# Two-layer graph attention on one core: reordered first iteration, reordered last layer norm, and one program block for both passes

## What was changed

- First iteration: the masks and the adjacency loads of the next graph stand 8 slots earlier; the eight folding products stand in eight slots in place of one; the reduction of the parameters stands in the last iteration; the scaled high part of graph 1's values is written by four ScalarE operations per tile straight into float16 and the low part by four VectorE operations, where the values were scaled in place, copied once and subtracted once.
- Squares: one ScalarE square over 512 columns per tile in place of two over 256, in slots 13, 15, ..., 27; the bounds of layer 1 are taken in slot 29, outside the chain of logits.
- Layer 2's spreading product and what follows it stand one slot later.
- Last layer norm: the moments of a block stand before the shift of the block before it; ScalarE normalises all blocks but the last.
- The two passes share one program block and their semaphores; the general pass stands in a branch behind the split one.

```diff
-    L_PARAMETERS = 3 * T + 2
+    L_PARAMETERS = S1 + 3
+    L_NORMS1 = tuple(range(T + 5, 3 * T + 5, 2))
+    L_BOUNDS1 = S1 - 3
...
+            def adj_slots(i):
+                return tuple(L - T for L in L_ADJ) if first(i, 1) else L_ADJ
+            def in_place(b):
+                return split and not first(b, 2)
             def mask_slot(i, s):
                 if first(i, 0):
                     return s + 2
+                if first(i, 1):
+                    return 3 * T + s
                 return S1 - 1 + s
...
-                        if l1 and l2 and L == L_CHAIN2 + 3:
+                        if l1 and l2 and L == L_CHAIN2 + 4:
                             spread_A2(i)
...
-                        for k in range(2):
-                            act.wait_ge(norms1_ready, 2 * (b * T + n) + k)
-                            nc.scalar.activation(squares[:], raw1[:, n, k * D:(k + 1) * D], ACT.Square, scale=1.0 / VSCALE,
-                                                 accum_out=norms[:, k, n:n + 1]).then_inc(norms1_ready, 1)
+                        act.wait_ge(norms1_ready, b * T + n)
+                        nc.scalar.activation(squares[:], raw1[:, n, :], ACT.Square, scale=1.0 / VSCALE,
+                                             accum_out=norms[:, 0, n:n + 1]).then_inc(norms1_ready, 1)
...
-                    dst = of_head if split else v1[:, n, :, 0:F]
+                    dst = of_head if in_place(b) else v1s[:, n, :, 0, 0:F] if split else v1[:, n, :, 0:F]
                     for q in range(H):
                         last = nc.scalar.activation(dst[:, q, :], of_head[:, q, :], ACT.Copy, scale=E1[:, n, q:q + 1])
-                    if not split:
+                    if not in_place(b):
                         last.then_inc(v1_hi, 1)
                         return
...
+                    if not in_place(b):
+                        for q in range(H):
+                            last = nc.vector.scalar_tensor_tensor(out=v1s[:, n, q, 1, 0:F], in0=raw1[:, n, q * F:(q + 1) * F],
+                                                                  scalar=E1[:, n, q:q + 1], in1=v1s[:, n, q, 0, 0:F],
+                                                                  op0=ALU.mult, op1=ALU.subtract)
+                        last.then_inc(v1_lo, 1)
+                        return
...
-                        if split and first(i, 1) and l1 and L == L_PARAMETERS:
+                        if split and ends(i) and L == L_PARAMETERS:
                             take_parameters()
-                        if split and first(i, 1) and l1 and L == L_FOLD2:
-                            fold2()
+                        if split and first(i, 1) and l1 and 0 <= L - L_FOLD2 < FC * 2:
+                            fold2(L - L_FOLD2)
...
-                            finish_last(blocks2(i, L - S1 - 1))
+                            d = L - S1 - 1
+                            moments_last(blocks2(i, d))
+                            if d == L_TOGETHER:
+                                shift_last(range(L_TOGETHER))
+                            elif d > L_TOGETHER:
+                                shift_last((d - 1,))
+                            if d == T - 1:
+                                normalise_last(d)
...
-        for split in (True, False):
-            semaphores = []
-            with ExitStack() as pass_ctx:
-                one_pass(split, pass_ctx, semaphores)
-
-            nc.clear_and_free_semaphores(semaphores)
-            nc.all_engine_barrier()
+        def both_passes(engine, k):
+            split_pass[k](engine)
+            engine.wait_ge(semaphores["verdict_ready"], 1)
+            in_bounds = engine.value_load(verdict[0:1, 0:1], min_val=0, max_val=1)
+            with engine.If(in_bounds == 0):
...
+                general_pass[k](engine)
+            if k == 0:
+                wait_for_stores(engine)
...
+        nc.clear_and_free_semaphores([*semaphores.values(), pass_ended, pass_cleared, pass_started])
+        nc.all_engine_barrier()
```

More of the change, by code:

```diff
@@ L21 @@
 SPLIT_LARGE = 6e4
-SPLIT_SMALL = 16.0
+SPLIT_SMALL = (32.0, 16.0)
 G_FLOOR = -0.85
@@ L154, in build_gat @@
         rden2 = sb("rden2", [P, 4])
-        squares = sb("squares", [P, D], F16)
-        norms = sb("norms", [P, 3, T])
+        squares = sb("squares", [P, HF], F16)
+        norms = sb("norms", [P, 2, T])
         extremes = sb("extremes", [P, 2, 2])
@@ L173, in build_gat, with one_pass @@
         last_shift = sb("last_shift", [P, T])
-        def one_pass(split, pass_ctx, semaphores):
+        def one_pass(split, semaphores):
             def sem(name):
-                semaphores.append(nc.alloc_semaphore(f"{name}_{'split' if split else 'general'}"))
-                return semaphores[-1]
+                if name not in semaphores:
+                    semaphores[name] = nc.alloc_semaphore(name)
+                return semaphores[name]
             params1_loaded = sem("params1_loaded")
@@ L251, in one_pass @@
             holds_turned = sem("holds_turned")
+            verdict_ready = sem("verdict_ready")
             amax2_ready = sem("amax2_ready")
@@ L343, in closes, with turn_of @@
                 return isinstance(i, int) and i == B
+            def turn_of(d):
+                return max(0, d - L_TOGETHER + 1)
             def agg2_bank(i, d):
@@ L391, in run, with sync_program @@
                 body(B, 0)
[L393 to L405, removed]
+            def sync_program(sp):
                 def load_x(b, n, i):
@@ L434, in store_y @@
                 def store_y(b, d):
-                    if closes(b + 1) and d >= L_TOGETHER:
-                        hold(sp, last_normalised, d - L_TOGETHER + 1)
+                    if closes(b + 1) and d == T - 1:
+                        hold(sp, last_normalised, 1)
                     else:
@@ L452, in body @@
                             load_x(i + 2, L_X.index(L), i)
-                        if nxt and L in L_ADJ and not first(i, 0):
-                            load_adj(i + 1, L_ADJ.index(L), i)
+                        if nxt and not first(i, 0) and L in adj_slots(i):
+                            load_adj(i + 1, adj_slots(i).index(L), i)
                         if ends(i) and L == L_LAST_RESIDUALS:
@@ L520, in program, with tensor_program @@
                     run(sp, body)
[L521 to L527, removed]
+                program()
+            def tensor_program(pe):
                 def turn_w1():
@@ L717, in body @@
                             turn_amax2(i)
-                        if l1 and l2 and L == L_CHAIN2 + 3:
+                        if l1 and l2 and L == L_CHAIN2 + 4:
                             spread_A2(i)
-                        if split and closes(i) and L == S1 + 6:
+                        if split and closes(i) and L == S1 + 5:
                             turn_holds()
@@ L760, in program, with scalar_program @@
                     run(pe, body)
-                when_needed(pe, program)
-            @block.scalar
-            def _(act):
+                program()
+            def scalar_program(act):
                 def normalise1(i, m):
@@ L835, in take_norms1 @@
                         act.wait_ge(v1_raw, b * T + n + 1)
-                        if first(b, 2) and not first(b, 1) and n == 0:
-                            act.wait_ge(bounds1_taken, 5 + 1)
-                        for k in range(2):
-                            act.wait_ge(norms1_ready, 2 * (b * T + n) + k)
-                            nc.scalar.activation(squares[:], raw1[:, n, k * D:(k + 1) * D], ACT.Square, scale=1.0 / VSCALE,
-                                                 accum_out=norms[:, k, n:n + 1]).then_inc(norms1_ready, 1)
+                        if n == 0 and not first(b, 1):
+                            act.wait_ge(bounds1_taken, 5 * b + 1)
+                        act.wait_ge(norms1_ready, b * T + n)
+                        nc.scalar.activation(squares[:], raw1[:, n, :], ACT.Square, scale=1.0 / VSCALE,
+                                             accum_out=norms[:, 0, n:n + 1]).then_inc(norms1_ready, 1)
                 def finish_first(q):
@@ L914, in copy_raw2 @@
                     if split:
-                        nc.scalar.activation(squares[:, 0:D], bank[:, 0:D], ACT.Square, accum_out=norms[:, 2, n:n + 1])
+                        nc.scalar.activation(squares[:, 0:D], bank[:, 0:D], ACT.Square, accum_out=norms[:, 1, n:n + 1])
                     nc.scalar.mul(raw2[:, n, :], bank[:, 0:V2W], VSCALE).then_inc(v2_raw, 1)
@@ L933, in body @@
                                 copy_raw2(i, n)
-                        if l1 and l2 and L == L_CHAIN2 + 5:
+                        if l1 and l2 and L == L_CHAIN2 + 6:
                             exponents2(i)
@@ L955, in body @@
                             nc.scalar.copy(grow1[:], misc_ps[0:H * T, 2 * P:3 * P]).then_inc(grow1_ready, 1)
-                        if closes(i) and L < L_TOGETHER:
```

(102 more changed lines are left out.)

13 lines of the change are left out of this document (5 added, 8 removed).

## The program it belongs to

```python
mask = (adj > 0) | jnp.eye(N, dtype=bool)[None]
# gat_layer(x, mask, W, a_src, a_dst, bias, concat):
xl = (x @ W).reshape(B, N, H, F)
asrc = jnp.einsum('bnhf,hf->bnh', xl, a_src)
adst = jnp.einsum('bnhf,hf->bnh', xl, a_dst)
e = jax.nn.leaky_relu(asrc[:, :, None, :] + adst[:, None, :, :], NEG_SLOPE)
e = jnp.where(mask[..., None], e, NEG_INF)
attn = jax.nn.softmax(e, axis=1)
out = jnp.einsum('bsdh,bshf->bdhf', attn, xl)   # heads joined in layer 1, their mean in layer 2
# the whole:
h = jax.nn.elu(gat_layer(x, mask, W1, att_src1, att_dst1, b1, concat=True))    # H = 4, F = 128
h = gat_layer(h, mask, W2, att_src2, att_dst2, b2, concat=False)               # H = 1, F = 256
x = _layernorm(x + h)
```

## Where the time went without the edit

| what | value |
|---|---|
| median of three runs | 873.12 us |
| the profiled execution's own time | 873.53 us |
| its span | 871.6 us |
| TensorE, VectorE, ScalarE, GpSimd busy in the span | 800.5, 712.6, 565.8, 167.6 us |
| 80 to 148 us: TensorE, VectorE, ScalarE busy, of 68 us | 56.50, 50.66, 48.16 us |
| 148 to 750 us: TensorE busy, of 602 us | 582.36 us |
| 850 to 860 us: TensorE, VectorE busy, of 10 us | 5.21, 6.41 us |
| 860 to 872 us: TensorE, VectorE busy, of 12 us | 0.00, 0.66 us |

### Profiler output for the unedited kernel

The page is one execution under the profiler, slowest core; times in us unless marked ns, Lnnn a source line. Parts: engine busy times, 40 slices in busy tenths (PEclk is TensorE's granted clock), DMA queues, the critical chain, the costliest instruction groups (busy, mean ns, idle before and its releaser), DMA issues.

```text
span 871.6 us, 24721 instructions
## 1 busy us (share of the span) xinstructions
PE 800.5 (92%) x9449; PEld 733.9 (84%) x9449; DVE 712.6 (82%) x1562; ACT 565.8 (65%) x1800; POOL 167.6 (19%) x235
## 2 busy tenths in 40 slices
PE   6769879999999999999999999999999999999992
PEld 5569868998898988988898988989889888989882
DVE  4796759789887988879887989969887898996493
ACT  4757576876758675785758766686658857554411
POOL 0000000011620137001540116101450006211321
PEclk9789999999999999999999999999999999999997
DMA  8211240234121341333222341314324141230011
GB/s 270 88 55 38 105 146 26 81 128 159 50 87 56 129 158 56 105 124 122 79 69 86 122 159 56 109 52 149 120 78 138 50 140 62 93 110 2 14 38 53
DMA packets 45007, 81.94 MB, mean 94 GB/s; under 512 B 5520, under 2 KB 31824, under 8 KB 44880
## 3 DMA queue, kind: packets, MB, share of 16 engines
q1 hardware_dynamic: 44880, 80.27, 28.1%
HBM read 71.70 MB, written 8.55 MB: 92 GB/s over the span
## 4 chain that ended last, share of the span: by engine, by line
PE 51%; DVE 25%; ACT 8%; issue 8%; POOL 4%; DMA 2%; SPq 1%; POOLq 0%; ACTq 0%; DVEq 0%
PE pair_ps L615 10%; PE acc L649 9%; PE acc L651 9%; PE acc L650 9%; DVE p L1075 7%; DVE p L1066 7%; PE pair_ps L591 4%; PE misc_ps L591 4%; PE htr_ps L599 2%; POOL rstd L993 2%; DVE hT L1088 2%; PE pair_ps L565 2%; ACT z L782 1%; POOL rstd L991 1%; DVE v L1275 1%
## 5 line engine op out<-in xcount | busy, mean ns | idle before, releaser
L649 PE MATMUL acc<-v,p 128*128 128x129 f16 (+1 forms) x2528 | 497.9, 232 | 8.1 <-DVE v L1265 3.7
L651 PE MATMUL acc<-v,p 128*128 128x129 f16 (+1 forms) x2528 | 497.6, 231 | 0.0
L650 PE MATMUL acc<-v,p 128*128 128x129 f16 (+1 forms) x2528 | 497.3, 230 | 0.0
L1066 DVE SCALAR_TENSOR_TENSOR p<-G,ug,mask 128x1024 f32<-128x1024 f32 x248 | 316.7, 1278 | 0.0
L649 PEld LDWEIGHTS acc<-v,p 128*128 128x128 f16 x2528 | 250.0, 99 | 17.7 <-DVE v L1265 5.6
L650 PEld LDWEIGHTS acc<-v,p 128*128 128x128 f16 x2528 | 249.0, 99 | 14.1
L651 PEld LDWEIGHTS acc<-v,p 128*128 128x128 f16 x2528 | 247.3, 98 | 6.6
L1000 POOL TENSOR_TENSOR y<-y,bias 128x256 f32<-128x256 f32 x48 | 49.0, 1025 | 422.2 <-DMA y<-in_x_dram 421.2
L771 ACT ACTIVATE z<-acc,rden 128x128 f32<-128x128 f32 x256 | 90.7, 365 | 60.8 <-DVE rden L1080 60.6
L615 PE MATMUL pair_ps<-w,hT 128*128 128x258 f32 x512 | 122.9, 386 | 7.8 <-DVE hT L1088 6.5
L615 PEld LDWEIGHTS pair_ps<-w,hT 128*128 128x128 f32 x512 | 94.2, 192 | 22.6 <-DVE hT L1088 8.7
(11 more groups left out here) (166 smaller groups left out, 1061.7 us busy)
## 6 DMA issues: line engine op xcount, KB each, us to landing
adj<-in_adj_dram SPq DMA_DIRECT2D x64, 512.0 KB, 4.9
G<-g_rows SPq DMA_DIRECT2D x38, 512.0 KB, 4.0
x_t<-in_x_dram SPq DMA_DIRECT2D x64, 128.0 KB, 2.1
y<-in_x_dram SPq DMA_DIRECT2D x48, 128.0 KB, 4.3
out_dram<-y SPq DMA_DIRECT2D x48, 128.0 KB, 1.7
raw<-in_x_dram SPq DMA_DIRECT2D x16, 128.0 KB, 3.4
out_dram<-raw SPq DMA_DIRECT2D x16, 128.0 KB, 1.7
hT<-in_L_gnn_W_dram SPq DMA_DIRECT2D x2, 256.0 KB
```

What stands on the lines that cost most here:

```text
L649: nc.tensor.matmul(dst, p_hi, v_lo, start=(s == 0), stop=False)
L650: nc.tensor.matmul(dst, p_hi, v_hi, start=False, stop=False)
L651: return nc.tensor.matmul(dst, p_lo, v_hi, start=False, stop=(s == T - 1))
L1066: nc.vector.scalar_tensor_tensor(out=p[:, (par + u) % 2, s, :], in0=pair_ps[:] if in_psum else G1[:, u % 2, :], scalar=ug1[:, par, 0, s * ...
```

## Timing with the edit

New time over old: 0.9829, so faster.

The changed kernel takes 857.94 us (median of four executions, 856.85 to 859.83) where the kernel before takes 872.90 us beside it; the ratio is 0.9829, 95% interval 0.9810 to 0.9848. The profiled execution is the slowest of the four, 859.83 us, so stages are compared within the traces, and medians with medians.

A forecast was written before the change was run, and what follows sets the result against it. TensorE was taken to set the time over most of the run (busy in 97% from 148 to 750 us); 3 + 2.5 + 7 + 3 = 15.5 us off 873.1 gave 857.6 us, range 851 to 865.

The forecast's parts named there:

- First iteration: Between 80 and 148 us, TensorE idle for 11.5 us: reduction moved, folding spread, ScalarE's second pass dropped, masks earlier; 7 us gained.
- moves to a stretch near the end where VectorE was idle: The reduction over the weights, 2.27 us in the first iteration's chain, goes to idle VectorE time; part of the 7 us.
- The middle: Later spreading removes 2.4 us of row-maximum waits, one square per tile part of the 3.8 us behind xT; 3 us.
- The order of the last layer norm: At the end, VectorE starts the next block's moments during GpSimd's power, ScalarE normalises all but the last; 3 us off.
- One program block: Behind the last store issue, one of two program blocks, rounds of clearing semaphores and barriers goes; 2.5 us.
- The way to the other side: Masks and folding crowd VectorE in slots 24 to 31, ScalarE's copies 3 us late per later iteration; 877 us, slower 0.03.

## Review

### Why the prediction was right

The main cause of the gain is that two lumps of VectorE work in the first iteration no longer hold up TensorE. With the folding products in one slot again and the reduction of the parameters behind them, the first denominator of the next iteration came 6.6 us later (143.25 against 136.62 us), TensorE waited 4.3 us in one piece, and its clock then fell to a mean of 0.59 in the following 3.4 us. Measured against a kernel that has no reduction ahead of the last elu either, this part is worth 6.2 us (861.43 against 855.25 us); the whole change brought 15.0 us, with the loss at its last elu taken off. It was measured with the masks in their new slots, among the lumps, where the wait is longer than in the kernel before (4.3 against 3.4 us); the folding and the reduction were not parted from each other.

The forecast of 857.6 us was met by 857.94 us, but that its total came out so near is luck in part: one term gained nothing at the place where it was to gain, two gains came from waits and times that the sum had not counted, and a cost of about 4 us was left out. Here the lead is the time by which the changed kernel is ahead of the kernel before at the same instruction of their traces. Term by term:

- **First iteration, 7 us foreseen, 6.9 to 7.4 us found.** The size was right, the division wrong. It was credited to four things alike: the reduction moved away, the folding spread, ScalarE's second pass dropped, masks ahead of time. By the traces the first two carry most of it: with them put back the first denominator of the next iteration came 6.6 us later, with the masks and the scaling in place put back 1.15 us. The median of that second kernel was 3.7 us higher (861.63 us, from 857.80 to 862.30), which its trace does not explain, so the share of the other two stays open between 0.6 and 3.7 us. What the division missed is the price of a lump: not its own length, but the wait and, where it follows, the stretch at half clock behind it.
- **The reduction "moves to a stretch near the end where VectorE was idle".** This step failed. VectorE was idle for 6.6 us there, but behind the last elu of layer 1, on whose output TensorE's next product waits, and the reduction was put ahead of it. The elu came 2.3 us later, TensorE waited 2.8 us for it and then ran 3.3 us at half clock; the lead fell from 10.9 to 6.7 us in that iteration. Put behind the elu, in the same slot, the kernel took 855.25 us, 2.7 us less. A free stretch was read as free for the whole slot; which instruction of the slot releases the waiting engine was not asked.
- **The middle, 3 us foreseen, 4.0 us found, but not where it was sought.** The largest part, 2.4 us of TensorE's waits for the row maximum that a later spreading product was to remove, brought nothing there. Those waits are gone, but the instruction behind them, the transposition of the normalised product z, starts 3.68 us behind the iteration's first denominator in both kernels, as ScalarE makes z only behind a normalisation that waits for GpSimd. The two waits together went from 5.1 to 7.1 us, since the spreading product (0.38 us) no longer fills part of the gap. In each variant of the changed kernel that was run, the one with the squares in their old slots too, the wait for z is as long (6.7 to 7.4 us). The wait behind xT fell by 1.9 of 3.8 us, as forecast; and 3.7 us of waits for the projection's copies, which the sum had not counted, went too. With the square back in its old slots 1.9 us of the copies' waits came back and 2.3 us of the 4.0 were lost.
- **The order of the last layer norm, 3 us foreseen, 3.3 us found.** With the old order back, the last normalisation ended 6.13 us behind the last product in place of 2.84. In the time it is 2.35 us.
- **One program block, 2.5 us foreseen, 4 us found.** With two blocks the tail behind the last normalisation was 10.4 us in place of 6.3, and the kernel 3.0 us slower. The estimate had no row for a branch over the whole general pass: in the kernel before TensorE's branch alone took 4.21 us, 865.79 to 870.00 us, while no engine had work. In the changed kernel TensorE's branch runs beside the last blocks' work on the other engines, and behind the last store SyncE's lasts longest, 2.5 us from its end (853.41 us) to the next recorded instruction.
- **The way to the other side (VectorE crowded between slots 24 and 31, ScalarE's copies 3 us late in each iteration)** did not come there. VectorE is nearly full (3.96 of 4.00 us from 102 to 106 us), but TensorE is busy all of that time, since the pieces are short; and the copies' waits vanished. The crowding came at the end of the first iteration: a tile's low part in four pieces takes VectorE 1.13 us where one operation took 0.69, VectorE is busy without a gap from 132 to 137 us, and TensorE, busy for 2.37 of these 5.00 us, waits for it 2.6 us (1.4 in the kernel before).

The sum of what the traces show is 6.9 + 4.0 - 4.2 + 3.3 + 3.9 = 13.9 us for the profiled pair, whose span differs by 13.8 us; the changed kernel's profiled execution is its slowest, and the medians differ by 15.0 us.

The chances gave 0.94 to faster and 0.03 to the same. The gain is clear of the noise, but it is 1.7%; if faster is to mean 2% or more, the forecast of 857.6 us lay outside of it as well, and chances and forecast did not fit each other.

On the clock, the Trainium skill says on its page "TensorE: Matmul & The Clock Gate", section "What's actually happening", that the default state is throttled and activity releases the throttle. The trace agrees in part: the stretch at 0.50 follows one in which TensorE was busy for 0.19 of 2.90 us, and both are gone where the reduction stands behind the elu; but in the kernel with two program blocks the same wait (busy for 0.09 of 2.90 us) was followed by the clock at 1.00.

On the branch, the page "Runtime: NRT & Kernel Launch" of the Trainium skill, section "Instruction fetch mechanics", says that a taken branch to a target outside of what has been fetched stalls the engine. The 4.21 and 2.5 us agree with it; no run here takes the jump away.

### What to carry to other kernels

Work on an in-order engine that nobody waits for is still on the path of all that stands behind it: place it behind the instruction that releases the waiting engine, not just in a slot whose engine looks idle, and cut lumps into pieces that fit between two such instructions. Price a lump by the wait that it causes, and add the clock that the waiting TensorE may lose after it (here 2.3 us of wait, and 1.5 us of clock in four traces of five). Before a wait is counted as a gain, ask what the next instruction of that engine waits for: here one wait went and the next took its place. When a total comes out as forecast, still take the lead at landmarks stage by stage: here a loss of 4.2 us was hidden by gains that were sized too small or not counted, and undoing it gave 2.7 us more.

### What the runs showed of the hardware

Skipping a large untaken program is not free: a branch over the general pass took TensorE 4.21 us in the kernel before and 4.27 us with two program blocks again, and SyncE 2.5 us in the changed kernel. And the granted clock need not follow a wait of TensorE in each execution: with the reduction ahead of the last elu TensorE waited 2.8 to 3.0 us in five kernels; behind that it ran for some 3.3 us at 0.50 in four of the traces, and at 1.00 in the fifth. The waits of 1.4 us and less in the repeated iterations of the changed kernel leave the clock at full (1.00 from 148 to 750 us).
